# Where the attention pieces stand among the score sets of a stage

**Profile.** One profiled execution on the slowest core, in us unless ns is written; L12 is line 12 of the kernel. 1 busy time (PEld: TensorE's weight loads), 2 busy tenths in 40 slices (PEclk: granted clock), 3 DMA queues, 4 the chain that ended last, 5 costly groups with the idle time before them and its releaser, 6 DMA issues.

```text
span 629.1 us, 21769 instructions
## 1 busy us (share of the span) xinstructions
PE 618.5 (98%) x9757; PEld 365.1 (58%) x9757; DVE 556.0 (88%) x1073; ACT 536.4 (85%) x805; POOL 19.9 (3%) x26
## 2 busy tenths in 40 slices
PE   7999999999999999999999999999999999999997
PEld 7655655655556555655556555665566555664553
DVE  6989899999997799989997899998997799889653
ACT  3999969987999689977999689968999599986672
POOL 2010001000100000000100000001000000001000
PEclk9999999999999999999999999999999999999999
DMA  6000000000000000000000000000000000000001
GB/s 229 3 3 2 2 3 2 2 2 3 2 3 1 2 3 3 3 2 3 2 3 2 2 3 2 2 2 3 2 2 2 2 3 3 2 2 3 1 2 34
DMA packets 3644, 5.50 MB, mean 9 GB/s; under 512 B 2400, under 2 KB 2912, under 8 KB 3424
## 3 DMA queue, kind: packets, MB, share of 16 engines
q1 hardware_dynamic: 2832, 2.72, 1.4%
q10 hardware_dynamic: 720, 1.41, 0.7%
HBM read 3.60 MB, written 0.52 MB: 7 GB/s over the span
## 4 chain that ended last, share of the span: by engine, by line
PE 89%; DVE 8%; DMA 2%; issue 1%; ACT 0%; ACTq 0%; POOL 0%; DVEq 0%
PE ps L1215 65%; PE ps L1255 5%; DVE D L372 5%; PE ps L1243 3%; PE ps L1185 3%; PE ps L1193 3%; DMA const<-cols 2%; PE ps L1235 1%; PE ps L1205 1%; PE ps L1361 1%; PE ps L1311 1%; PE ps L1325 1%; PE ps L1375 1%; PE ps L1198 1%; PE ps L1176 1%
## 5 line engine op out<-in xcount | busy, mean ns | idle before, releaser
L1215 PE MATMUL ps<-D,hot 128*32 128x256 f32 x8064 | 455.0, 380 | 1.4 <-DVE D L372 1.0
L1215 PEld LDWEIGHTS ps<-D,hot 128*32 128x32 f32 x8064 | 252.2, 110 | 187.0 <-issue 23.7
L371 ACT ACTIVATE D<-qn,neg_x 128x1024 f32<-128x1024 f32 x211 | 224.0, 1145 | 10.8 <-PE ps L1215 10.5
L371 ACT ACTIVATE D<-xc,neg_x 128x1024 f32<-128x1024 f32 x202 | 215.4, 1152 | 16.6 <-PE ps L1215 16.4
L372 DVE TENSOR_SCALAR D<-xc,neg_x 128x1024 f32<-128x1024 f32 x310 | 209.7, 750 | 1.8 <-PE ps L1215 1.2
L372 DVE TENSOR_SCALAR D<-qn,neg_x 128x1024 f32<-128x1024 f32 x301 | 203.4, 750 | 2.0 <-PE ps L1215 1.6
L432 ACT ACTIVATE A<-ps,neg_xw 128x128 f32<-128x128 f32 x128 | 44.9, 366 | 6.7 <-PE ps L1235 5.4
L821 DVE TENSOR_TENSOR V<-ps,row 128x512 f32<-128x512 f32 x32 | 20.6, 686 | 9.3 <-PE ps L1193 9.2
L432 ACT ACTIVATION_READ_ACCUMULATOR A<-ps,neg_xw 128x1 f32 x128 | 26.6, 208 | 0.0
L1255 PE MATMUL ps<-AT,V 128*64 128x128 f32 x256 | 26.4, 285 | 0.0
L780 DVE TENSOR_SCALAR xc<-ps,const,inv_wk 128x256 f32<-128x256 f32 x32 | 15.2, 538 | 11.9 <-PE ps L1185 6.0
(11 more groups left out here) (182 smaller groups left out, 332.4 us busy)
## 6 DMA issues: line engine op xcount, KB each, us to landing
const<-cols SPq DMA_DIRECT2D x1, 1099.0 KB, 11.3
const<-cols ACTq DMA_DIRECT2D x1, 640.0 KB, 9.8
xc<-x_t SPq DMA_DIRECT2D x1, 520.0 KB, 7.8
row<-rows ACTq DMA_DIRECT2D x1, 512.0 KB, 11.6
out<-D SPq DMA_DIRECT2D x4, 128.0 KB, 2.0
xc<-x_t SPq DMA_DIRECT2D x2, 130.0 KB, 2.6
xc<-x_t SPq DMA_DIRECT2D x1, 260.0 KB, 5.7
row<-rows ACTq DMA_DIRECT2D x1, 149.0 KB, 5.9
```

The source lines that it names most:

```text
L371: return nc.scalar.activation(dst, qn[S % 2][:, :, b, :], ACT.Relu, bias=minus_x)
L1215: ins = nc.tensor.matmul(R(S)[32 * g:32 * g + 32, hd, :], hot[:, hd, at:at + 32], D[:, n % SLOTS, g, hd * GC:(hd + 1) * GC], start=False, ...
```

**Starting point.**

- median of 3 runs: 631.0 us (630.94 to 633.91)
- profiled execution: time, span: 631.03 us, 629.1 us
- TensorE matmul busy: 618.5 us (98%)
- VectorE busy: 556.0 us (88%)
- ScalarE busy: 536.4 us (85%)
- L1215, `distances`: 455.0 us busy, 1.4 us idle before it
- L372 and L371, the pieces on VectorE and ScalarE: 413.1 and 439.4 us busy

**Computes.**

```
h = conv_over_tokens(x), normalised over tokens and channels, then prelu
v = layernorm(h) @ wqv_w.T + wqv_b                    # q, vf, vb for 8 heads
k = x[:, :, None, :] * wk
s = -sum_w |q[b,s,h,:] - k[b,t,h,:]| / sqrt(w)        # L1 distance, not a product
a = softmax over s, with one extra row of zeros
o = (einsum('bsdh,bshw->bdhw', a, vf) + einsum('bdsh,bshw->bdhw', a, vb)).sum(heads)
h = h + x + (o * sigmoid(1.702 * o)) @ fanin_w.T + fanin_b
h = h + top-2 of 6 experts (three 64x64 layers each) of layernorm(h)
```

**Modification.** In stages from S = 1 on, the side work of TensorE stands behind other sets:

| piece | before | after |
|---|---|---|
| `transpose_a` 0, 1, 2, 3 | k = 2, 4, 6, 8 | k = 4, 4, 7, 8 |
| `mix` 0, 1, 2, 3 | k = 5, 7, 9, 11 | k = 7, 7, 11, 11 |
| a stage's own extra (x or x2 transposed, fan-in, router) | k = 6 | k = 7 |
| q projections | k = 8, 10 | the same |
| v projections (S < 7) | k = 12, 13 | k = 13, 13 |

ScalarE copies the third and fourth part of transposed A behind its sets 8 and 10 instead of 9 and 11. It makes two pieces of the set k = 6 in stages from S = 2 on, and four in more of the others. Three elementwise steps of the convolution's last part move from the start of stage 1 into the end of stage 0. In the tail, `transpose_x2(1)` and its copy come later.

```diff
         def act_pieces(S, k):
-            four = k in (1, 2, 4, 5, 7, 8, 10, 11, 13, 14) if S == 0 else k in ((14,) if S == 1 else (4, 9, 14))
-            return ((0, 1), (1, 1), (2, 1), (3, 1)) if four else ((0, 1), (2, 1), (3, 1))
+            if S > 1 and k == 6:
+                return ((0, 1), (2, 1))
+            four = {0: (1, 2, 4, 5, 7, 8, 10, 11, 13, 14), 1: (12, 14), 5: (0, 9, 10, 12, 14), 7: (0, 9, 10, 11, 12, 13)}
+            if k in four.get(S, (0, 9, 12, 14)):
+                return ((0, 1), (1, 1), (2, 1), (3, 1))
+            return ((0, 1), (2, 1), (3, 1))
...
-                        if k in (5, 7, 9, 11):
-                            save_at(S - 1, k // 2 - 2)
+                        if k in (5, 7, 8, 10):
+                            save_at(S - 1, (5, 7, 8, 10).index(k))
...
             first_relu(0)
-            save_x2t(1)
             exps(NG - 1, 2)
             save_at(NG - 1, 0)
             exps(NG - 1, 3)
+            save_x2t(1)
...
+                        if k == 12:
+                            affine(2, 0)
                         if k == 14:
                             conv_variance(2)
+                            affine(2, 1)
+                            affine(2, 2)
...
-                        if k == 14:
+                        if k == (14 if S + 1 == NG else 15):
                             save_v(S, 1, (side(S, 1), side(S, 2)), 0)
...
                         if k == 0:
-                            affine(2, 0)
-                            affine(2, 1)
-                            affine(2, 2)
-                        if k == 1:
                             prelu(2, 0)
                             prelu(2, 1)
+                        if k == 1:
...
-                        if k in (2, 4, 6, 8):
-                            transpose_a(S - 1, k // 2 - 1)
-                        if k in (5, 7, 9, 11):
-                            mix(S - 1, (k - 5) // 2)
+                        for j in {4: (0, 1), 7: (2,)}.get(k, ()):
+                            transpose_a(S - 1, j)
+                        for j in {7: (0, 1), 11: (2, 3)}.get(k, ()):
+                            mix(S - 1, j)
+                        if k == 7:
+                            pe.wait_ge(e_ready, 4 * S)
+                            if S in (1, 2, 4):
+                                transpose_x(S // 2 + 2)
+                            if S == 5:
+                                project_y(0)
+                            if S == 6:
+                                transpose_x2(0)
+                            if S == 7:
+                                router_second(0)
+                        if k == 8:
+                            if S in (1, 2, 4):
+                                pe.wait_ge(neg_x_ready[S // 2 + 2], 2)
...
+                            transpose_a(S - 1, 3)
...
-                            if k == 12:
+                            if k == 13:
                                 pe.wait_ge(q_ready, 2 * (S + 1) + 4)
                                 project_v(S, 1, (side(S, 1), side(S, 2)))
...
             last_distances(1)
             pe.wait_ge(v_ready, 2 * NG)
-            transpose_x2(1)
             first_layer(0)
             last_distances(2)
             transpose_a(NG - 1, 0)
             last_distances(3)
+            transpose_x2(1)
             transpose_a(NG - 1, 1)
```

More of the change, by code:

```diff
@@ L1446, in _ @@
                     else:
-                        if k in (2, 4, 6, 8):
-                            transpose_a(S - 1, k // 2 - 1)
-                        if k in (5, 7, 9, 11):
-                            mix(S - 1, (k - 5) // 2)
+                        for j in {4: (0, 1), 7: (2,)}.get(k, ()):
[15 more added lines that the diff above has]
+                                pe.wait_ge(neg_x_ready[S // 2 + 2], 2)
+                            if S == 5:
+                                pe.wait_ge(h_ready[0], 1)
+                            if S == 6:
+                                pe.wait_ge(x2t_ready[0], 1)
+                            if S == 7:
+                                pe.wait_ge(logit_read[0], 1)
+                            transpose_a(S - 1, 3)
                         if S + 1 < NG:
@@ L1473, in _ @@
                             project_v(S, 0, (side(S, 0), side(S, 3)))
[L1474 to L1479, removed]
                     if S in (2, 4, 6) and k == 11:
                         weigh_x(S // 2 + 1)
[L1482 to L1487, removed]
-                    if S == 6:
[L1489 to L1493, removed]
+                    if S == 6:
                         if k == 10:
@@ L1497, in _ @@
                     if S == 7:
[L1498 to L1502, removed]
                         if k == 8:
```

**After the run.** The kernel now needs 1.2% less time.

The changed kernel takes 624.62 us (median of 4 runs, 624.22 to 625.88) against 630.97 us for the kernel before beside it: a ratio of 0.9882, with an interval of 0.9863 to 0.9901. The two medians are 6.35 us apart; divided they give 0.9899, which lies in that interval. I had forecast 627.2 us, between 625.4 and 630.0; the direction was right and the gain was larger than the range allowed.

The account below looks back on a forecast made before the run. The prediction took TensorE to bound the kernel almost everywhere. From 631.0 us it subtracted 4.6 for joins and added 0.8 for new waits, giving 627.2 us, between 625.4 and 630.0.

Parts of the forecast that it names:

- What bounds the kernel: Almost everywhere in the kernel, TensorE was claimed to be the bound, busy for 618.5 of 629.1 us.
- What a join saves: TensorE's side work in stages 1 to 7: joining two pieces saves about 0.14 us, 33 joins 4.6 us.
- New waits in the stages: VectorE's lead absorbs most waits; 0.1 to 0.15 us a stage, 0.8 us in all; ScalarE can catch up.
- The affine steps: Stage 1's affine steps only move into stage 0; their effect was put at zero.
- the moves in the tail: The tail's reordered work concerns only short waits; its effect was put at zero.
- the strongest way to a slower kernel: VectorE late at sets seven and eight of seven stages, about 1.3 us each stage, 9 us in all; about 635.5 us.

**Why the prediction was right in direction and too small in size.**

I had forecast 627.2 us, between 625.4 and 630.0; measured were 624.62, a gain of 6.35 us instead of 3.8.

**What bounds the kernel: right.** I took TensorE's own work and its changes of work as the bound. TensorE has the same 9757 matmuls and is busy 610.9 us instead of 618.5, in a span that fell from 629.1 to 622.4.

**What a join saves: the term that was mis-sized.** A join puts a piece of side work behind the same score set as another, so that TensorE leaves the score matmuls and returns to them once less. I priced it at 0.14 us, from one place where a transpose and the q projection already stood together, and took that for all 33 joins: 4.6 us. That term measured about 7.5 us instead of 4.6. With everything else of the change in both kernels, TensorE's new order alone made the stages 1 to 7 shorter by 5.3 us, net of 2.2 us of waits that it opened. In the stage without any wait before or after, five joins took the length from 69.30 to 67.96 us: 0.27 us each. The place I had read joins two unlike pieces, which use TensorE's array in different forms, and there only the return to the score matmuls is saved (0.14 us). Most of the joins of the change bring alike pieces together, of one form, and those save a second amount between them: two transposes 0.14 (0.58 + 0.59 became 1.03), two parts of the product with V 0.14 (1.02 + 1.02 became 1.90), two v projections 0.20 (1.06 + 1.06 became 1.92). Two runs show this second amount. With the v projections taken apart again, the stage without waits grew by 0.34 us, which is the return and the second amount together; with the places kept and a transpose put between two parts of the product, the same three pieces took 2.64 instead of 2.48 us. In five stages the change gives 0.14 to 0.20 us of this back, as it moves a piece of form 128\*128 from beside a transpose to behind a product with V; that cost had no term in the forecast either. This agrees with the Trainium skill, TensorEngine Tiling (Array Packing), Key Properties, by which changing the tiling mode, and not merely the tile, drains TensorE: the score matmuls, transposes, products with V and projections are recorded as 128\*32, 128\*128, 128\*64 and 64\*128. That a drain is the mechanism is the page's word; the runs show the time of each change of form.

**New waits in the stages: right in kind, too small.** I allowed 0.8 us for a VectorE that falls behind, and nothing for ScalarE, which had the set with two pieces to catch up. The changed kernel has waits in stage 1 (0.31 us, for ScalarE; with TensorE's order as before and all else changed there was none), 2 (0.50, ScalarE), 4 (0.50, ScalarE) and 5 (0.58, VectorE); with the 0.07 us that the overlap of neighbours loses at each, 2.2 us. In stages 2 and 4 ScalarE waits for the transposed x, which stands a set later now, and TensorE then waits for ScalarE's piece of set 9; the set with two pieces does not prevent it, as the same 0.50 us stood there without it. First ScalarE, then TensorE, in stage 2:

```profile
191.43 0.60 ACT L397 ACTIVATE XT<-ps 128x512 f32<-128x512 f32 x1 [1.88 <-PE ps L1173]
```

```profile
197.13 7.11 PE L1221 MATMUL ps<-D,hot 128*32 128x256 f32 x128 [0.50 <-ACT D L376]
```

**The affine steps, put at zero: wrong.** These are three elementwise steps of VectorE, 1.84 us together, moved from the start of stage 1 into stage 0. Everything of the change except TensorE's new order made stage 1 shorter by 1.53 us and no other; of what else it changes, only the prelu behind these steps, one set earlier, touches VectorE's first sets of that stage. VectorE had been late there, by 0.68 us before the fifth set and less before others. I had read VectorE's slack from one window of another stage; stage 1 had 69.94 us of VectorE work in 71.26, stage 3 had 64.14 in 69.30.

**The last stage and the tail: the moves in the tail were put at zero and the wait before it was missed.** With TensorE's new order alone, the stages gave 5.2 us and 2.2 came back as a wait at the last sets, for VectorE, while the tail of the changed kernel is only 0.23 us longer than before; with only the last stage's shares put back into the changed kernel, the same wait of 2.05 us stood there. So the strongest way to a slower kernel that I named, VectorE late at the seventh and eighth set of seven stages, 9 us in all, shows only once at that place (0.58 us before the eighth set of stage 5); the large wait for VectorE stands at the end of the last stage instead, and only without the new shares. ScalarE's shares there, 53 pieces instead of 51 with the added ones placed late, take it away. The new shares in stages 2, 3, 4 and 6 changed no length by more than 0.1 us, and stage 5 is 0.48 us longer with them (69.84 against 69.36).

**The sum.** The main cause of the 6.35 us are the joins on TensorE, which save changes of form: 5.2 us in the stages, net of waits, when made alone, and 5.3 when added last. The affine work moved out of VectorE's late start of stage 1 gives 1.5 us. From the start of stage 0 on, TensorE's new order alone gives 3.0 us and everything else alone 1.6, together 4.6; made together they give 6.6. Of the 2.0 between, 1.9 are the wait before the last sets, which the joins open and the last stage's shares close; the rest are small differences of both signs in the stages, +0.5 us in stage 5 and -0.4 in stage 1 the largest.

**What to carry to other kernels.**

Where TensorE alternates between forms of matmul, count the changes of form, not the places. Each cost 0.14 to 0.20 us here, for float32 and the forms of this kernel. Two alike pieces joined at one place save two changes, two unlike ones save one, and an alike neighbour that is moved away is a change to pay. Take the price of a join from a pair of the kind you are about to join, and look up VectorE's and ScalarE's slack in each stage, the last one above all, since a faster TensorE arrives there first where they are still behind. A part of a change that gives nothing alone can be what lets another part keep its gain: with the last stage's shares but without the joins that stage kept its 60.79 us, and with both it and the tail kept what the joins gave.

**What the runs showed of the hardware that was not expected.**

The first microseconds of the program, the same in these kernels, vary by more than some of the differences under test. The first stage began at 17.1 us after the start in the changed kernel's trace and at 20.4 us in the one with the last stage's shares put back, where nothing before stage 7 differs. The convolution's matmuls ran longer there. TensorE's timeline, first of the changed kernel, then of the other:

```profile
7.34 1.19 PE L1152 MATMUL ps<-A,xc 128*128 128x128 f32 x8
...
9.78 0.39 PE L1149 MATMUL ps<-A,ones 128*128 128x128 f32 x2
```

```profile
8.20 2.05 PE L1152 MATMUL ps<-A,xc 128*128 128x128 f32 x8
...
12.61 0.64 PE L1149 MATMUL ps<-A,ones 128*128 128x128 f32 x2
...
14.85 0.39 PE L1149 MATMUL ps<-A,ones 128*128 128x128 f32 x2
```

From some 14 us on they are as short as in the other trace. The column of the granted clock shows 1.00 in both, and the DMA share from 8 to 14 us is much the same (0.78 and 0.81), so neither tells the two apart, and the cause stays open. The Trainium skill, TensorE: Matmul & The Clock Gate, says under What's actually happening that how many matmuls run slowly at the start differs from run to run; the durations fit that, the clock column does not show it. The medians of the five experiments lie 0.7 to 1.7 us further above the changed kernel's than their lengths from stage 0 on do, and the kernel before, run again beside four of them, took 632.68 us instead of 630.97; so the lengths are the ones to compare.
